# A graph kernel's first microseconds rewritten: who loads and centres the first pairs, and when the second pair is prepared

**Trace summary.** The page is one execution under the profiler, slowest core; times in us unless marked ns, Lnnn a source line. Parts: engine busy times, 40 slices in busy tenths (PEclk is TensorE's granted clock), DMA queues, the critical chain, the costliest instruction groups (busy, mean ns, idle before and its releaser), DMA issues.

```text
span 771.0 us, 20913 instructions
## 1 busy us (share of the span) xinstructions
PE 751.0 (97%) x5730; PEld 666.0 (86%) x5730; DVE 662.2 (86%) x2863; ACT 646.2 (84%) x1283; POOL 355.8 (46%) x611
## 2 busy tenths in 40 slices
PE   7799999999999999999999999999999999999995
PEld 6588898889898899889889988989988988998884
DVE  5778889999888999988998988899998899898763
ACT  3777889889889888988988988988898898888863
POOL 5724345544435554444555444455444455522211
PEclk9999999999999999999999999999999999999999
DMA  3211212102212211221220221121121121011100
GB/s 113 56 56 57 56 40 64 61 29 63 64 41 62 64 33 55 63 63 41 63 63 27 64 63 49 53 64 49 40 64 58 45 63 57 26 49 50 51 15 15
DMA packets 47026, 40.68 MB, mean 53 GB/s; under 512 B 4800, under 2 KB 38208, under 8 KB 46912
## 3 DMA queue, kind: packets, MB, share of 16 engines
q1 hardware_dynamic: 46912, 39.35, 17.2%
HBM read 34.81 MB, written 4.52 MB: 51 GB/s over the span
## 4 chain that ended last, share of the span: by engine, by line
PE 92%; issue 2%; ACT 2%; DVE 2%; DMA 1%; POOL 1%; SPq 0%; DVEq 0%; POOLq 0%; ACTq 0%
PE psT L331 42%; PE psY L331 21%; PE psM L331 14%; PE psX L331 11%; PE psX L399 1%; PE psM L416 1%; PE psM L427 1%; DMA eb<-edge_values 0%; DVE Wsc L637 0%; DMA cst<-in_packed 0%; ACT KG L950 0%; DVE msg L645 0%; ACT ex L899 0%; ACT dsq L967 0%; DMA edge_values<-erow 0%
## 5 line engine op out<-in xcount | busy, mean ns | idle before, releaser
L331 PE MATMUL psT<-parts,Q 128*128 128x384 f32 (+1 forms) x1280 | 265.4, 330 | 6.3 <-DVE Wsc L637 5.2
L950 ACT ACTIVATE KG<-psT 128x512 f32<-128x512 f32 x320 | 188.7, 590 | 62.3 <-PE psT L331 57.5
L637 DVE SCALAR_TENSOR_TENSOR Wsc<-KG,cst,psT 128x128 f32<-128x128 f32 x640 | 195.6, 343 | 22.6 <-ACT KG L950 15.0
L331 PEld LDWEIGHTS psT<-parts,Q 128*128 128x128 f32 x1280 | 190.5, 190 | 10.9 <-DVE Wsc L637 4.0
L331 PE MATMUL psY<-Wsc,msg 128*128 128x128 f32 x1280 | 198.3, 278 | 0.0
L645 DVE SCALAR_TENSOR_TENSOR msg<-psT,eT,KG 128x128 f32<-128x128 f32 x640 | 193.9, 344 | 1.4 <-PE psY L331 0.9
L331 PE MATMUL psT<-wT,hid 128*128 128x128 f32 x1280 | 194.7, 274 | 0.3 <-DVE msg L645 0.3
L331 PEld LDWEIGHTS psY<-Wsc,msg 128*128 128x128 f32 x1280 | 168.3, 192 | 18.1 <-issue 16.3
L331 PEld LDWEIGHTS psT<-wT,hid 128*128 128x128 f32 x1280 | 171.8, 191 | 2.7 <-issue 1.0
L1103 POOL TENSOR_SCALAR tt<-mv 128x2 f32<-128x2 f32 x32 | 7.5, 233 | 283.8 <-DVE mv L627 283.8
L904 ACT ACTIVATE hid<-ex,half_c 128x768 f32<-128x768 f32 (+1 forms) x96 | 95.8, 998 | 0.0
(11 more groups left out here) (102 smaller groups left out, 1175.2 us busy)
## 6 DMA issues: line engine op xcount, KB each, us to landing
eb<-edge_values SPq DMA_DIRECT2D x128, 160.0 KB, 3.1
adjin<-in_adj SPq DMA_DIRECT2D x32, 128.0 KB, 3.0
xin<-in_x SPq DMA_DIRECT2D x32, 128.0 KB, 3.0
xpost<-in_x SPq DMA_DIRECT2D x32, 128.0 KB, 3.0
out<-res SPq DMA_DIRECT2D x32, 128.0 KB, 2.9
edge_values<-erow SPq DMA_DIRECT2D x64, 5.0 KB
iota<-in_slots SPq DMA_DIRECT2D x1, 320.0 KB, 5.3
cst<-in_packed SPq DMA_DIRECT2D x1, 320.0 KB, 5.7
```

Of the source, the lines that this page charges most:

```text
L331: return nc.tensor.matmul(o, a, b, start=start, stop=stop)
L637: v.scalar_tensor_tensor(Wsc[b.p4][:, t * P:(t + 1) * P], KG[b.p4][:, t, 0, :], tcol[:, t:t + 1], psT[:, bank(b, t), 1, :], ALU.is_equal, ...
L950: a(KG[b.p4][:, t - 1:t + 1, :, :], psT[:, k:k + 2, 0:3:2, :], ACT.Copy).then_inc(S["gc_d"], 1)
```

**Old kernel.**

| what | us |
|---|---|
| measured time, median of 3 | 773.04 |
| profiled execution, its own time | 772.81 |
| span of its profile | 771.0 |
| PE busy | 751.0 (97%) |
| DVE busy | 662.2 (86%) |
| ACT busy | 646.2 (84%) |
| POOL busy | 355.8 (46%) |

**Computes.**

```python
def _L0_gnn_ref(r, e, A, ...):
    g = jnp.exp(coeff * (e[:, :, :, None] - offsets) ** 2)          # 64 gaussians of each edge
    h = ssp(jnp.einsum('bijg,fg->bijf', g, W1) + b1)
    Wf = (jnp.einsum('bijf,gf->bijg', h, W2) + b2) * A[:, :, :, None]
    rf = jnp.einsum('bjd,fd->bjf', r, Wa)
    y = jnp.einsum('bjf,bijf->bif', rf, Wf * A[:, :, :, None])
    y = ssp(jnp.einsum('bif,df->bid', y, Wd1) + bd1)
    return jnp.einsum('bid,ed->bie', y, Wd2) + bd2
def _L1_gnn_ref(x, adj, W, b):
    step = lambda h: jax.nn.swish(jnp.einsum('bij,bjd->bid', adj, h) @ W + b)
    return step(step(x))
h = jnp.maximum(_layernorm(x), 0.0)
x = x + _L0_gnn_ref(h, adj, adj, ...)
h = jnp.maximum(_layernorm(x), 0.0)
x = x + _L1_gnn_ref(h, adj, ...)
```

**Patch.** The first x is loaded by a DMA that ScalarE starts, ahead of its table load. The subtraction of the mean and the rectifier of pairs 0, 1 and 2 go from GpSimd to ScalarE (`first_centred`; GpSimd keeps the small operations, `first_deviations`). Pairs 0 and 1 get PSUM places of their own in place of psA. The transposes and the eviction of the four weights go from the prologue into step 0, and the load of those weights goes behind that of the second pair. A new `first_step` on each engine prepares the second pair in step 0: its offsets and keys too, which stood in step 1. VectorE casts `upper` after the first statistics. The dummy products in the prologue are 26 + 10 + 24 instead of 26 + 12 + 10 + 8 + 26. The diff, cut; the rest passes the new places to the functions that read them and leaves pair 1 out of step 1's offsets and keys:

```diff
+        def rank_place(c):
+            return psT[:, 0, 0:2, :] if c == 0 else psY[:, 0:2, :] if c == 1 else psA
+
+        def h1T_place(c):
+            return psT[:, 1, 0:2, :] if c == 0 else psX[:, 0, 0:2 * P].rearrange("p (k n) -> p k n", k=2) if c == 1 else psA
+
+        def rf_place(c):
+            return psT[:, 2, 0:2, :] if c == 0 else h1T_place(c)
+
+        def offsets_place(c):
+            return psY[:, 2, 0:4] if c == 1 else psO
...
             sp.dma_start(cst[:, 0:C_W], packed[:, 0:C_W]).then_inc(S["wa_in"], 16)
-            load_x(Batch(0))
             sp.dma_start(iota[:, :], slots.to_broadcast((P, T))).then_inc(S["iota_in"], 16)
-            sp.dma_start(cst[:, C_W:C_ALL], packed[:, C_W:C_ALL]).then_inc(S["w_in"], 16)
             load_x(Batch(2))
             load_adj(Batch(2))
+            sp.dma_start(cst[:, C_W:C_ALL], packed[:, C_W:C_ALL]).then_inc(S["w_in"], 16)
             sp.dma_start(row_bc[:, :], rows.to_broadcast((P, R_ALL))).then_inc(S["row_in"], 16)
             load_x(Batch(4))
             steps(sp, step)
...
                 if (b + -2).within(NB):
                     pe.wait_ge(S["erow_d"], b.n - 1)
                 psX_free(b)
-                mm(psO[:, 0:2], upper_s[:, :], deg[:, :])
-                mm(psO[:, 2:4], upper[:, :], deg[:, :]).then_inc(S["offs_d"], 1)
+                mm(place[:, 0:2], upper_s[:, :], deg[:, :])
+                mm(place[:, 2:4], upper[:, :], deg[:, :]).then_inc(S["offs_d"], 1)
...
-                    pe.wait_ge(S["rf_d"], 1)
+                    pe.wait_ge(S["adjT_d"], 1)
                 else:
...
                 pe.wait_ge(S["maskN_d"], q.pair + 1)
-                bank_free(pe, q, "rank")
-                both(lambda k: mm(psA[:, k, :], maskN[:, k, :], upper[:, :])).then_inc(S["rank_d"], 1)
+                if q.pair == 0:
+                    pe.wait_ge(S["w_cast"], 6)
+                elif q.pair == 1:
+                    pe.wait_ge(S["wa_done"], 1)
+                else:
+                    bank_free(pe, q, "rank")
+                both(lambda k: mm(place[:, k, :], maskN[:, k, :], upper[:, :])).then_inc(S["rank_d"], 1)
...
+                place = h1T_place(f.pair)
                 pe.wait_ge(S["h1_d"], 2 * f.pair + 2)
-                pe.wait_ge(S["rf_d"], f.pair)
-                bank_free(pe, f, "h1T")
-                both(lambda k: nc.tensor.transpose(psA[:, k, :], h1[:, k, :], ident)).then_inc(S["h1Tp"], 1)
+                if f.pair == 1:
+                    pe.wait_ge(S["w_done"], 1)
+                elif f.pair > 1:
+                    pe.wait_ge(S["rf_d"], f.pair)
+                    bank_free(pe, f, "h1T")
+                both(lambda k: nc.tensor.transpose(place[:, k, :], h1[:, k, :], ident)).then_inc(S["h1Tp"], 1)
...
+                place = rf_place(f.pair)
                 pe.wait_ge(S["h1T_d"], f.pair + 1)
-                bank_free(pe, f, "rf")
-                both(lambda k: mm(psA[:, k, :], h1T[:, k, :], WaT)).then_inc(S["rfp"], 1)
+                if f.pair == 0:
+                    pe.wait_ge(S["wa_done"], 1)
+                elif f.pair > 1:
+                    bank_free(pe, f, "rf")
+                both(lambda k: mm(place[:, k, :], h1T[:, k, :], WaT)).then_inc(S["rfp"], 1)
...
-                if q.within(NB):
+                if q.within(NB) and q.pair > 1:
                     offsets(b, q)
...
-                    both(lambda k: mm(psA[:, k, :], h1T[:, k, :], WaT)).then_inc(S["rfp"], 1)
-                    pe.wait_ge(S["w_done"], 1)
+
+            def first_step(b):
+                second = Batch(2)
+                expands(b, 0)
+                adjacency(second)
+                expands(b, 2)
+                pe.wait_ge(S["w_in"], 16)
+                for k in range(4):
+                    nc.tensor.transpose(psW[:, k * P:(k + 1) * P], wraw[:, k, :], ident).then_inc(S["w_tr"], 1)
+                ranks(second)
+                expands(b, 4)
+                expands(b, 6)
+                transposed(second)
+                offsets(b, second)
+                expands(b, 8)
+                features(second)
             first = Batch(0)
-            spare = psY[:, 3, :]
+            spare = psT[:, 3, 3, :]
             pe.wait_ge(S["w_cast"], 3)
             keep_warm(spare, 26)
             pe.wait_ge(S["wa_in"], 16)
             pe.wait_ge(S["a_in0"], 16)
             both(lambda k: nc.tensor.transpose(psA[:, k, :], adjin[0][:, k, :], ident)).then_inc(S["adjTp"], 1)
             nc.tensor.transpose(psWa, wa_raw, ident).then_inc(S["wa_tr"], 1)
-            pe.wait_ge(S["w_cast"], 6)
-            pe.wait_ge(S["wa_done"], 1)
-            pe.wait_ge(S["maskN_d"], 1)
-            pe.wait_ge(S["adjT_d"], 1)
-            both(lambda k: mm(psA[:, k, :], maskN[:, k, :], upper[:, :])).then_inc(S["rank_d"], 1)
-            keep_warm(spare, 12)
+            ranks(first)
+            transposed(first)
+            keep_warm(spare, 10)
             offsets(Batch(-1), first)
-            keep_warm(spare, 10)
-            pe.wait_ge(S["h1_d"], 2)
-            pe.wait_ge(S["rank_c"], 1)
-            both(lambda k: nc.tensor.transpose(psA[:, k, :], h1[:, k, :], ident)).then_inc(S["h1Tp"], 1)
-            keep_warm(spare, 8)
-            pe.wait_ge(S["h1T_d"], 1)
-            both(lambda k: mm(psA[:, k, :], h1T[:, k, :], WaT)).then_inc(S["rfp"], 1)
-            pe.wait_ge(S["w_in"], 16)
-            for k in range(4):
-                nc.tensor.transpose(psW[:, k * P:(k + 1) * P], wraw[:, k, :], ident).then_inc(S["w_tr"], 1)
-            keep_warm(spare, 26)
+            features(first)
+            keep_warm(spare, 24)
             steps(pe, step)
...
             v.memset(mhalf[:, :], -0.5).then_inc(S["w_cast"], 1)
             v.memset(ones[:, :], 1.0).then_inc(S["w_cast"], 1)
             v.memset(one_c[:, :], 1.0).then_inc(S["w_cast"], 1)
-            dve.wait_ge(S["wa_in"], 16)
-            v.tensor_copy(upper[:, :], cst[:, C_U:C_U + P]).then_inc(S["w_cast"], 1)
-            v.tensor_copy(upper_s[:, :], cst[:, C_US:C_US + P]).then_inc(S["w_cast"], 1)
-            dve.wait_ge(S["w_cast"], 6)
...
                 else:
                     odd_step(b)
+            def first_step(b):
+                second, third, nxt = Batch(2), Batch(4), b + 1
+                lists_and_messages(b, 0)
+                distances(nxt)
+                adjacency_out(1)
+                lists_and_messages(b, 2)
+                owners(nxt)
+                ranks_out(1)
+                degrees(1)
+                lists_and_messages(b, 4)
+                lists_and_messages(b, 6)
+                offsets_out(b, 1)
+                lists_and_messages(b, 8)
+                keys(second)
+                statistics(third, 0)
+                statistics(third, 1)
+
             first, second = Batch(0), Batch(2)
-            adjacency_out(0)
             statistics(first, 0)
             statistics(first, 1)
+            dve.wait_ge(S["wa_in"], 16)
+            v.tensor_copy(upper[:, :], cst[:, C_U:C_U + P]).then_inc(S["w_cast"], 1)
+            v.tensor_copy(upper_s[:, :], cst[:, C_US:C_US + P]).then_inc(S["w_cast"], 1)
+            dve.wait_ge(S["w_cast"], 6)
+            adjacency_out(0)
             ranks_out(0)
             degrees(0)
             offsets_out(Batch(-1), 0)
...
             a = nc.scalar.activation
+            act.dma_start(xin[0][:, :, :], x[bass.ds(0, 2)].rearrange("b n d -> n b d")).then_inc(S["x_in0"], 16)
             nc.scalar.preload_act_table_set("natural_log_exp_and_others")
+
+            def first_centred(f):
+                c = f.pair
+                act.wait_ge(S["ng1_d"], c + 1)
+                wait(act, S["h1Tp"], c)
+                for k in range(2):
+                    a(h1[:, k, :], xin[f.pp][:, k, :], ACT.Relu, bias=tt1[:, 1, k:k + 1]).then_inc(S["h1_d"], 1)
...
                 chunk_copies(b, 1)
+                if q.pair == 2:
+                    first_centred(q)
                 if f.within(NB):
                     gaussians(f)
...
                 else:
                     odd_step(b)
+            def first_step(b):
+                second = Batch(2)
+                chunk_copies(b, 1)
+                first_centred(second)
+                chunk_copies(b, 3)
+                act.wait_ge(S["w_tr"], 4)
+                a(wT[:, 0:4, :].rearrange("p k n -> p (k n)"), psW, ACT.Copy).then_inc(S["w_done"], 1)
+                chunk_copies(b, 5)
+                chunk_copies(b, 7)
+                transposed_out(1)
+                chunk_copies(b, 9)
+                features_out(second)
+
+            first_centred(Batch(0))
             act.wait_ge(S["wa_tr"], 1)
             a(WaT, psWa, ACT.Copy).then_inc(S["wa_done"], 1)
             transposed_out(0)
             features_out(Batch(0))
             act.wait_ge(S["w_cast"], 6)
-            act.wait_ge(S["w_tr"], 4)
-            a(wT[:, 0:4, :].rearrange("p k n -> p (k n)"), psW, ACT.Copy).then_inc(S["w_done"], 1)
-
```

(95 more changed lines are left out.)

**Predicted.** The prediction took TensorE to be busy almost without a gap from about 40 us, and the start-up path to run through batch 0's edge row and its broadcast. It summed 773.0 - 1.2 = 771.8 us, range 770.2 to 772.9.

**Outcome.** New time over old: 0.9976, so close to no change.

The kernel after takes 771.94 us, the median of 20 runs (771.57 to 775.01); the kernel before took 773.09 us in 20 runs beside it (772.39 to 775.81). The ratio is 0.9976, 95% interval 0.9967 to 0.9985. Single times lie in two groups some 2 us apart, the upper one with a lower mean granted clock (0.991 to 0.996 against 0.996 to 0.998, in the 58 executions of the kernel before beside the later kernels), and ratios and medians also move with how many executions fell into it (above 774 us: 7 of 20 before against 1 of 20 after, and 22 of 35 and 11 of 23 in the two sets of those 58). So the gain is 1.9 us by the ratio, 1.15 us by the medians and 1.0 us by the two profiled spans. What follows explains the last; the rest of the ratio's gain stays open. A span is that of one execution: in 19 of the 20 of the kernel after it lay between 769.8 and 770.8 us.

The account below looks back on a forecast made before the run.

Parts of the forecast that it names:

- only time before about 40 us can be won: TensorE is busy 399.95 of 400 us later, so only earlier idle time and dummy products can be removed.
- step 0 starts 2.8 us earlier, near 9.5 us: Prologue: early x load, ScalarE centring and moved weight eviction give features near 8.6 us, GpSimd's split ending near 9.5 us.
- the denser step 0 takes 0.8 us back: Step 0 on VectorE: the second pair's offsets and keys, added there, take back 0.8 us of the earlier start.
- ScalarE waits in step 1 for the third pair's mean, ahead of the edge row: Step 1: mean at 19.5 to 20.2 us, after GpSimd's split and VectorE's statistics; edge row 0.7 to 1.4 us earlier.
- the rest moves along with it: Behind batch 0's edge row: store, broadcast load and squares shift by the row's 0.7 to 1.4 us.
- without the stall the whole gain of 2.5 us would show: Step 1: if ScalarE's stall is short, the whole gain of some 2.5 us shows, giving 770.5 us.
- the gain in step 1 on VectorE vanishes in the wait for the broadcast: Step 1: the time VectorE saves as the keys are gone is lost waiting for the edge row's broadcast.
- The sum, 771.8 us with 770.2 to 772.9: Whole kernel: 773.0 - 1.2 = 771.8 us; faster by over 0.2%: 0.40, within 0.2%: 0.53, slower: 0.07.

**Why the prediction was right, and where its steps were off.**

**The main cause.** The kernel became about 1 us faster in the profiles (770.0 against 771.0 us; 771.94 against 773.09 us in the medians, ratio 0.9976) because step 0 starts 2.4 us earlier (9.98 instead of 12.37 us), of which step 1 gives back more than 1 us: there ScalarE centres the third pair ahead of batch 0's edge row, and waits 1.79 us for its mean. The product that makes the row was even done 2.8 us earlier (18.71 and 21.52 us), but the row was evicted only 1.1 us earlier (20.45 and 21.56). With the prologue alone put back, step 0 started at 12.23 us, and the span was 772.0 us: 2.0 us longer than the change, and 1.0 us longer than the kernel before. So in the profiles the earlier start brought 2.0 us, and the rest of the change cost 1.0 us. The timed runs bear out the first (ratio 1.0003 with the prologue put back, 0.9976 for the change); of the second their interval (0.9990 to 1.0015) says nothing.

**That only time before about 40 us can be won: right.** From 200 to 600 us TensorE was busy 399.95 of 400 us in both. Some time was lost behind it, as said below.

**That step 0 starts 2.8 us earlier, near 9.5 us: right in kind, 0.4 us too large.** It started at 9.98 us. The terms do not add up to 9.5: features ready near 8.6 us, a cast of 0.4 to 0.7 us and a subtraction of 0.7 us on GpSimd give 9.7 to 10.0 us. Two of them were off and cancelled: the features were ready at 8.12 us, 0.5 us earlier, and GpSimd's subtraction took 1.18 us, 0.5 us longer, beside VectorE's `Q` (the one-hot matrix of the list), which took 1.10 us. The prediction put the gain down to the load, the centring on ScalarE and the weight eviction out of the way. With the load on ScalarE's queue and the centring on ScalarE alone put into the kernel before, step 0 started at 12.78 us and the time stayed where it was (ratio 1.0001, 0.9985 to 1.0017): TensorE transposed the centred pair at 8.80 us though it was ready at 5.70 us, since 22 dummies, at 0.11 us each, and the offsets stood ahead of it. The order on TensorE was a condition that the prediction did not name.

**That the denser step 0 takes 0.8 us back: too large.** VectorE's last list of step 0 ends at 17.67 us, 7.7 us after the first expansion; before it was 7.3 us (19.67 and 12.37). The cost was 0.4 us. That the two errors of 0.4 us cancel, so that 2.0 us of earlier lists were forecast and came (19.67 and 17.67 us), is luck.

**That ScalarE waits in step 1 for the third pair's mean, ahead of the edge row: right.** The mean was put at 19.5 to 20.2 us and came at 19.81 us. GpSimd had the second pair's split done at 18.88 us and waited for VectorE's third statistics, so of the two producers that were named it was VectorE that set the mean. The edge row was put at 20.2 to 20.9 us and started at 20.45 us, 1.1 us earlier than before, inside the 0.7 to 1.4 us.

**That the rest moves along with it: right up to about 90 us, then 0.5 us short.** The squares came 1.3 us earlier, the sum of batch 4's messages 1.5 us (91.64 and 93.13 us); at 400 us the distance is 1.1 us and at 706 us it is 1.0 us. VectorE's copies of the summed messages, in the timelines of the kernel before and, below, of the kernel after, show it:

```profile
93.13 0.26 DVE L670 COPY yT<-psY 128x128 f32<-128x128 f32 x1
...
399.66 0.28 DVE L670 COPY yT<-psY 128x128 f32<-128x128 f32 x1
...
706.34 0.29 DVE L670 COPY yT<-psY 128x128 f32<-128x128 f32 x1
```

```profile
91.64 0.27 DVE L691 COPY yT<-psY 128x128 f32<-128x128 f32 x1
...
398.54 0.28 DVE L691 COPY yT<-psY 128x128 f32<-128x128 f32 x1
...
705.32 0.29 DVE L691 COPY yT<-psY 128x128 f32<-128x128 f32 x1
```

From the first to the second copy the kernel before takes 306.53 us, the kernel after 306.90 us. The four kernels that keep the new prologue and alter step 1 take 306.79 to 306.94 us; the kernel before with early load and centring takes 306.40 us, and the change with the old prologue 306.30 us. So the 0.4 us go with the new prologue and not with the rest of the change, although the work between the copies is the same; what costs them is open.

**That without the stall the whole gain of 2.5 us would show: wrong.** With the third pair centred on ScalarE behind the edge row, the row started at 19.65 us instead of 20.45, and the time was the same (ratio 0.9973 against 0.9976, span 770.2 us). With TensorE's transposes of that pair moved back too, the row went out at 18.92 us, and the span was 770.6 us, not shorter. Two things stood behind the row that the prediction left out. The store that follows it took 2.28 and 2.2 us instead of 1.25, so that the broadcast was issued at 22.22 and 21.44 us against 22.00. And there is a second path to the squares (the first work on the broadcast row), from the third pair over TensorE and the chunk copies: in the change it ended 0.35 us before the broadcast landed, and with the transposes moved back it held the squares until 26.25 us, at half clock from about 22.5 us on.

**That the gain in step 1 on VectorE vanishes in the wait for the broadcast: right.** In the kernel after, ScalarE had its chunk copies done at 25.70 us and waited 0.35 us for the broadcast.

**The sum, 771.8 us with 770.2 to 772.9: held**, at 771.94 us. Its 1.2 us lie within the 0.7 to 1.4 us of the edge row and are not worked out further; the row came 1.1 us earlier and the span is 1.0 us shorter. The chances split between "within 0.2%" (0.53) and "faster" (0.40), and the result lies on that border: 0.15% by the medians, 0.24% by the ratio.

**What to carry to other kernels.**

An earlier start pays only as far as the next thing that does not come with it: follow every path into the next meeting point (here a round trip through DRAM and an engine that runs in program order), not only the longest, since the second may be 0.35 us behind. In an engine's program order, what waits for a far producer holds back the ready work behind it: here it kept a row that was ready at 18.71 us until 20.45 us. Putting it behind that work is worth a try, but no run here gained by it, as the store, the other engines' order and the clock took the gain. Dummy products put into a gap in which a transfer is awaited sped up what had time; in both kernels that had them the clock then fell on the path, and in the one with nothing else changed the span was 1.6 us longer than without them.

**What the runs showed of the hardware.**

**The clock.** A gap on TensorE was followed by half clock in some kernels and not in others. After 1.89 us idle (18.71 to 20.60 us) the change ran at 1.2 GHz from about 21.3 to 24.7 us; the kernel with dummies in that gap fell to 1.2 GHz at about 28.8 us, after an idle stretch from 26.1 to 28.2 us. The change with the old prologue stood idle for the same 1.89 us in front of the same products (20.95 to 22.84 us), and again from 28.3 to 30.3 us, and kept full clock up to 33 us. So the length of one gap did not decide it here. In the Trainium skill, "TensorE: Matmul & The Clock Gate", section "What's actually happening", the activity window is called free-running, one that "doesn't reset when your kernel starts", and two levels of the clock are given, 1.2 and 2.4 GHz; that agrees with these runs, in which equal gaps at different times ended differently and whole stretches read 0.50 or 1.00.

**The small store.** The store of the edge row (5 KB) took 1.25 us from its start in the kernels before and after and 1.25 to 1.27 us in three others, and 2.28 us in two kernels in which ScalarE evicts the row ahead of the third pair's centring (2.2 us in a third). Absolute time does not tell them apart: 2.28 us when started at 20.69 us, 1.25 us at 20.73 us. What does tell them apart in all eight traces is one packet of 8 KB on the profile's instruction queue (q14). In the three kernels with the long store it moved between the store's start and its end, next to the store's own packets (at 20.7 to 20.9, 21.4 to 21.7 and 20.0 to 20.1 us); in the five others it had moved before the store started (in the kernel after at 19.9 to 20.0 us, with the store from 20.73 us). That this packet lengthens the store is not shown; no run moved it by itself. The last packet of a long store comes 0.9 to 1.0 us ahead of its end, against 0.3 us in the kernel after, so it is mostly the end that comes late and not the data. The Trainium skill, "DMA: Bandwidth & Descriptors", section "Latency and other measured facts", puts most of a transfer's fixed cost on the round trip that confirms the data in the target memory and calls HBM the slowest target; that the time lies behind the last packet agrees with it.

**The first microseconds.** The rate at which the prologue's dummy products run differs between executions. Ten of them took 0.56 us in the kernel after, and 1.09 us in the kernel before and in the one with the early load alone, although the clock column reads 1.00 in both cases. Two kernels with the same prologue show what it is worth: with 10 dummies in 0.56 us the first expansion started at 9.98 us, with 10 in 1.07 us at 11.13 us. So up to 1.2 us of the start hang on when the rate rises, more than the rest of the change costs. In the profile of the kernel before it cost little: there GpSimd's centring ended at 8.37 us and the transposes started at 8.42 us; with the old prologue and fast dummies step 0 started at 12.23 us instead of 12.37.
